# Decoder kernel: causal masks as 64 by 64 tiles behind the scores, and the sorted stage's layer-norm scalars made between gathers

## The chip, the cores and the metric

The kernel runs on one core of a Trainium2 chip. A core has five engines with instruction streams of their own: TensorE (PE in the rows; its weight loads are PEld), VectorE (DVE), ScalarE (ACT), GpSimd (POOL) and SyncE (SP). They meet only at semaphores. The metric is the time of one execution on the device in microseconds (us), lower is better, as the median of several executions.

## The reference

A two-layer pre-norm decoder on `x` of 64 samples, 128 positions, 128 features; a context of 77 positions per sample feeds the cross-attentions. The two parts that the change touches are the first layer's self-attention and its mixture of experts.

```python
def _L0_attn_ref(x, W_dq, W_uq, W_dkv, W_uk, W_uv, W_o):     # 16 heads of 8 features
    ...
    scores = jnp.einsum('bqhd,bkhd->bhqk', Q, K) / math.sqrt(D_K)
    causal = jnp.tril(jnp.ones((Sx, Sx), dtype=bool))
    scores = jnp.where(causal, scores, -jnp.inf)
    attn = jax.nn.softmax(scores, axis=-1)
    out = jnp.einsum('bhqk,bkhd->bqhd', attn, V).reshape(Bx, Sx, N_HEADS * D_K)
    return out @ W_o

def _L0_ffn_ref(x, Wg, W1, W2, W3):                          # 8 experts, two per position
    ...
    topk_scores, topk_idx = jax.lax.top_k(scores, TOP_K)
    gate = jax.nn.silu(jnp.einsum('td,ehd->teh', xt, W1))
    up = jnp.einsum('td,ehd->teh', xt, W2)
    y = jnp.einsum('teh,edh->ted', gate * up, W3)
    ...
```

## The kernel before, in words

The program runs the sub-layers one after the other: self-attention (names begin with `a_`), cross-attention (`x_`), the sorted experts (`f_`), then the second layer's three. All 64 samples stay in on-chip memory between them.

**Self-attention** (`self_attention`). `run_slots` goes over the samples as a pipeline: in one slot each engine does, in an order that is written out by hand, one step of each of up to eight samples (TURN, PROJECT, SCORE, SHIFT, WEIGH, VALUE, LAST, OUT). A loop body holds four slots. The 16 heads lie as 4 strips of 32 rows, so a score matmul uses a quarter of TensorE's rows (the operands are `32x128`), and four strips write four accumulation banks `ps_s[0..3]`, each 128 x 512: four heads of 128 columns. These same four banks are used twice in a slot. In the first half they take the *natural* scores, queries on the partitions, from which VectorE takes each row's maximum (L512). In the second half they take the *shifted* scores, keys on the partitions, with the maximum already taken off the queries (`q_shift`); ScalarE makes the exponentials of them (L421).

The causal mask is a matmul: the identity `ident16` (bf16) times a 128 x 128 mask of 0 and -1e30, repeated over the four heads of a bank, adds it into the bank. Before, this opens each bank, and the scores accumulate on top:

```python
nc.tensor.matmul(bank[:, :].rearrange("p (t k) -> p t k", t=GROUP), c.ident16[:, :],
                 mask[:, :].unsqueeze(1).broadcast_to([P, GROUP, P]), start=True, stop=False)
```

On TensorE a slot is, in order: four query masks, each waiting for the exponential that last read its bank (`exp_done`); scores (L317); the output projection of another sample (L351); the query projection (L340); four transposes (L362); the values (L373, in tiles of 32 columns); four key masks (`opened`), each waiting for its bank's maxima (`max_done`); a transpose of the next input (L383); the shifted scores (L333); a transpose (L391); the key projection (L340); the value projection (L398); four transposes (L405). On ScalarE a slot is: signed queries (L431), L437, L442, exponential of bank 0, L449, exponential 1, signed keys (L456), exponential 2, L464, exponential 3, L471.

**Sorted experts** (`sparse_experts`). Positions have been sorted by expert into 135 blocks of 128 rows. `run_blocks` runs them as a pipeline, eight blocks to a loop body, with 13 passes of the loop; what comes ahead and behind is written out straight. TensorE makes gate and up products (L1269) and the down product, VectorE copies each block's result out (`f_yo`, L1418), SP sends it to memory. POOL's part is not a loop: over the 64 samples, in groups of EACH = 4, it waits until the blocks that a sample can need have been made, and gathers that sample's two sets of rows with two indirect transfers (`f_yg`, L1338); VectorE adds them to `x` and takes the statistics. `scalars_of_four` turns the statistics of four samples into the scale and shift of the next layer norm: 16 short dependent POOL instructions (L193 to L222).

Of the kernel before, what the change touches and what calls it, by code (L numbers as in the profile page):

```python
# [22 lines left out]
P = 128  # L23
# [3 lines left out]
GROUPS = 4  # L27
GROUP = 4
STRIP = 32
EPS = 1e-5  # L30
MASKED = -1e30
UNROLL = 4
# [216 lines left out]
def self_attention(c, scale):  # L249
# [7 lines left out]
    with ctx:  # L257
# [37 lines left out]
        def strip(t):  # L295
            return slice(STRIP * t, STRIP * t + STRIP)

        def upto(sl, n):

            return min(n, B) if sl.fixed else n  # L300

        @block.tensor
        def _(pe):
            def masked(bank, mask):
                nc.tensor.matmul(bank[:, :].rearrange("p (t k) -> p t k", t=GROUP), c.ident16[:, :],
                                 mask[:, :].unsqueeze(1).broadcast_to([P, GROUP, P]), start=True, stop=False)

            def scores(at):
                s, u = at
                for g in range(GROUPS):  # L310
                    wait(pe, exp_done, (s + SCORE - WEIGH - 1) * GROUPS + g + 1)
                    masked(ps_s[g], c.mask_q)
                pe.wait_ge(q_ready, s + 1)
                pe.wait_ge(k_ready, s + 1)
                for j in range(GROUP):
                    for g in range(GROUPS):
                        ins = nc.tensor.matmul(ps_s[g][:, j * P:j * P + P], q[strip(g), u, j, :], k[strip(g), u, j, :],  # L317
                                               start=False, stop=j == GROUP - 1)
                ins.then_inc(nat_ps, 1)

            def opened(sl, at):
                s, u = at
                last = GROUPS * upto(sl, s + WEIGH - SCORE + 1)
                for g in range(GROUPS):
                    pe.wait_ge(max_done, last - GROUPS + g + 1)
                    masked(ps_s[g], c.mask_k)

            def shifted(at):
                s, u = at
                pe.wait_ge(shift_ready, s + 1)  # L330
                for j in range(GROUP):
                    for g in range(GROUPS):
                        ins = nc.tensor.matmul(ps_s[g][:, j * P:j * P + P], k[strip(g), u, j, :], q_shift[strip(g), u % 2, j, :],  # L333
                                               start=False, stop=j == GROUP - 1)
                ins.then_inc(sT_ps, 1)

            def project(at, w):
                s, u = at
                for g in range(GROUPS):
                    ins = nc.tensor.matmul(ps_qk[:, g * P:g * P + P], w[:, g, :], xT[:, u % 2, :], start=True, stop=True)  # L340
                return ins

            def slot(sl):
                projected = sl.step(PROJECT)
                if at := sl.step(SCORE):
                    scores(at)
                if at := sl.step(OUT):
                    s, u = at
                    pe.wait_ge(oT_ready, s + 1)
                    wait(pe, v_ready, upto(sl, s + OUT - PROJECT))  # L350
                    nc.tensor.matmul(ps_y, oT[:, :], c.w["a0_o"][:, :], start=True, stop=True).then_inc(y_ps, 1)  # L351
                if projected:
                    s, u = projected
                    pe.wait_ge(xT_ready, s + 1)
                    wait(pe, k_ready, s)
                    project(projected, c.a0_q).then_inc(q_ps, 1)
                if at := sl.step(SHIFT):
                    s, u = at
                    pe.wait_ge(pad_ready, s + 1)
                    wait(pe, o_ready, s + SHIFT - VALUE)  # L360
                    for g in range(GROUPS):
                        ins = nc.tensor.transpose(ps_z[:, g * P:g * P + P],  # L362
                                                  pad[:, u % 2, g, :, :].rearrange("p t r -> p (t r)"), c.ident[:, :])
                    ins.then_inc(pad_ps, 1)
                if at := sl.step(VALUE):
                    s, u = at
                    pe.wait_ge(exp_done, (s + 1) * GROUPS)
                    pe.wait_ge(v_ready, s + 1)
                    wait(pe, oz_ready, s)
                    for n in range(HEADS):  # L370
                        j, g = divmod(n, GROUPS)
                        h = GROUP * g + j
                        ins = nc.tensor.matmul(ps_o[strip(g), j * P:j * P + P], v1[:, u, h, :], e[:, u % 2, h, :],  # L373
                                               start=True, stop=True)
                    ins.then_inc(o_ps, 1)
                if at := sl.step(WEIGH):
                    opened(sl, at)
                if at := sl.step(TURN):
                    s, u = at
                    pe.wait_ge(xn_ready, s + 1)  # L380
                    wait(pe, v_ready, s - 1)
                    wait(pe, x_done, s + TURN - LAST)
                    nc.tensor.transpose(ps_x, xn[:, u % 2, :], c.ident[:, :]).then_inc(xT_ps, 1)  # L383
                if at := sl.step(WEIGH):
                    shifted(at)
                if at := sl.step(LAST):
                    s, u = at
                    pe.wait_ge(o_ready, s + 1)
                    wait(pe, xT_ready, upto(sl, s + LAST - TURN + 1))
                    wait(pe, x_done, s)  # L390
                    nc.tensor.transpose(ps_oT, o[:, u % 2, :], c.ident[:, :]).then_inc(oT_ps, 1)  # L391
                if projected:
                    s, u = projected
                    pe.wait_ge(q_ready, s + 1)
                    project(projected, c.a0_k).then_inc(k_ps, 1)
                    wait(pe, xT_ready, upto(sl, s + PROJECT - TURN + 1))
                    wait(pe, oT_ready, s + PROJECT - LAST + 1)
                    nc.tensor.matmul(ps_v, xT[:, u % 2, :], c.a0_v[:, :], start=True, stop=True).then_inc(v_ps, 1)  # L398
                if at := sl.step(VALUE):
                    s, u = at  # L400
                    pe.wait_ge(oz_ready, s + 1)
                    pe.wait_ge(shift_ready, upto(sl, s + VALUE - SHIFT + 1))
                    wait(pe, o_ready, s)
                    for j in range(GROUP):
                        ins = nc.tensor.transpose(ps_z[:, j * P:j * P + P], oz[:, j * P:j * P + P], c.ident[:, :])  # L405
                    ins.then_inc(z_ps, 1)
            run_slots(pe, slot, B, LAG)
# [5 lines left out]
        def _(act):  # L413
            act.wait_ge(made, 1)

            def exponential(at, g):
                s, u = at
                if g == 0:
                    act.wait_ge(sT_ps, s + 1)
                    wait(act, o_ps, s - 1)  # L420
                nc.scalar.activation(e[:, u % 2, GROUP * g:GROUP * g + GROUP, :],  # L421
                                     ps_s[g][:, :].rearrange("p (t q) -> p t q", t=GROUP),
# [79 lines left out]
        def _(dve):  # L502
# [4 lines left out]

            def maxima(at):
                s, u = at
                dve.wait_ge(nat_ps, s + 1)  # L510
                for g in range(GROUPS):
                    nc.vector.tensor_reduce(nmax[:, GROUP * g:GROUP * g + GROUP],  # L512
                                            ps_s[g][:, :].rearrange("p (t k) -> p t k", t=GROUP),
                                            AX.X, ALU.max, negate=True).then_inc(max_done, 1)
# [7 lines left out]
            def slot(sl):  # L522
# [16 lines left out]
                if at := sl.step(SHIFT):  # L539
                    s, u = at  # L540
                    dve.wait_ge(pad_ps, s + 1)
                    wait(dve, sT_ps, s - 1)
                    nc.vector.tensor_tensor(q_shift[:, u % 2, :, :], q[:, u, :, :].bitcast(F32), grouped(ps_z),
                                            ALU.add).then_inc(shift_ready, 1)
                if scored:
# [14 lines left out]
                    dve.wait_ge(x_done, s + 1)  # L560
                    nc.vector.bn_stats(c.stats[:, s, :], c.x[:, s, :]).then_inc(stats_done, 1)
                if projected:
                    wait(dve, sT_ps, projected[0] - 3)
                    parts(projected, 1, k, k_signed, k_ready)
                if at := sl.step(VALUE):
                    s, u = at
# [570 lines left out]
def sparse_experts(c):  # L1137
# [13 lines left out]
    with ctx:  # L1151
# [169 lines left out]
        def _(pool):  # L1321
# [4 lines left out]
                                                 None).then_inc(late, 16)  # L1326
            nc.gpsimd.memset(act_in[:, :, H:3 * P], 0.0).then_inc(padded, 1)
            for i in range(B):
                if i % EACH == 0 and i >= 2 * EACH:
                    pool.wait_ge(added, i - EACH)  # L1330
                    scalars_of_four(c, pool, scaled, rated, i - 2 * EACH, four, False, True)
                if i % EACH == 0:
                    for k in range(4):
                        pool.wait_ge(sent[k], 16 * len(range(k, done_by(i // EACH), 4)))
# [1276 lines left out]
def constants():  # L2611
# [1 line left out]
    r = np.arange(P)  # L2613
    strip = r % STRIP
    block = (strip[:, None] // HD == np.arange(GROUP)).astype(np.float32)
    later = np.where(r[None, :] > r[:, None], MASKED, 0.0)
    return {
        "ident": np.eye(P, dtype=np.float32), "a0_ident16": np.eye(P).astype(bf),
        "a0_mask_q": later.astype(bf), "a0_mask_k": later.T.astype(bf),
        "tri4": triangles(4),  # L2620
        "block": block,
        "ones_row": np.ones((1, P), np.float32),
# [100 lines left out]
```

## Time and profile before

| | |
|---|---|
| median of 3 runs | 3234.41 us (3226.0 to 3237.09) |
| the profiled execution | 3263.05 us, of which the span from first to last instruction 3260.9 us |
| mean granted TensorE clock | 0.958 of full speed |
| busy share of the span | PE 88%, PEld 73%, DVE 69%, ACT 61%, POOL 55% |

The profiled execution is one more execution; its own time stands beside its span, because sums made from its rows belong to it and not to the median. Busy shares are means over six sub-layers with different limits.

### The profile page before, as it was taken

The numbers are of one execution on the slowest core, as the hardware profiler recorded it, in microseconds if no ns is written. First come the engines' busy times: TensorE is split into PE (matmuls) and PEld (weight loads), VectorE is DVE, ScalarE is ACT, GpSimd is POOL, SyncE is SP. The second block draws the span as 40 slices with busy tenths as digits, with TensorE's granted clock in tenths as the row PEclk, the third lists the DMA queues.
The fourth block names the chain that finished last, engine by engine and source line by source line (L and its number), as shares of the span: only waits on it lengthen the run. The fifth ranks groups of instructions, "written<-read, shape, count | busy, mean of one in ns | idle before, by whom it ended". The sixth has DMA issues, their size and how long they took to land. (4 is left out here: it accounts for less than half of the span.)

```text
span 3260.9 us, 77410 instructions
## 1 busy us (share of the span) xinstructions
PE 2876.7 (88%) x24966; PEld 2373.3 (73%) x24967; DVE 2258.3 (69%) x4939; ACT 1998.5 (61%) x4307; POOL 1809.3 (55%) x3200
## 2 busy tenths in 40 slices
PE   5999999799999999959897799997589999999996
PEld 4666666588888888858786577776367777777775
DVE  4777777467666766545554699997777878787643
ACT  3555555466666666534443466665487777777762
POOL 2223232255666666624555677774576868676752
PEclk9999999799999999979999899998599999999998
DMA  4444444200000000022222100000000000000000
GB/s 131 138 134 122 128 137 134 78 2 6 13 13 13 13 12 13 16 82 76 73 73 67 36 0 0 0 0 1 1 1 5 5 8 5 8 5 8 8 5 10
DMA packets 205069, 128.65 MB, mean 39 GB/s; under 512 B 14256, under 2 KB 197528, under 8 KB 204184
## 3 DMA queue, kind: packets, MB, share of 16 engines
q1 hardware_dynamic: 196632, 108.57, 11.8%
q0 software_dynamic: 8192, 16.79, 1.8%
q8 instruction: 156, 2.56, 0.3%
q14 instruction: 89, 0.73, 0.1%
HBM read 34.82 MB, written 90.51 MB: 38 GB/s over the span
## 5 line engine op out<-in xcount | busy, mean ns | idle before, releaser
L1547 POOL TENSOR_TENSOR a_qk<-a_qkv 128x2048 f32<-128x2048 f32 x64 | 235.3, 3676 | 58.4 <-ACT a_qkv L1522 54.4
L1480 PE MATMUL a_ps_s<-a_qk,w_ident 128*128 128x256 f32 x1024 | 238.3, 387 | 27.5 <-POOL a_qk L1547 27.3
L960 POOL TENSOR_TENSOR x_p<-x_p,x_rz 128x1232 f32<-128x1232 f32 x64 | 143.9, 2248 | 170.8 <-DVE x_rz L1069 170.8
L1480 PEld LDWEIGHTS a_ps_s<-a_qk,w_ident 128*128 128x128 f32 x1024 | 193.2, 194 | 57.3 <-issue 23.0
L199 POOL TENSOR_TENSOR a_four<-stats 128x4 f32<-128x4 f32 (+1 forms) x47 | 9.6, 204 | 384.3 <-DVE stats L529 272.4
L1529 ACT ACTIVATE a_r<-a_o,w_a_rows 128x128 f32<-128x128 f32 x512 | 220.9, 523 | 2.1 <-DVE a_o L1579 2.1
L1338 POOL DMA_INDIRECT f_yg<-f_rows_out,f_index x128 | 122.8, 960 | 176.3 <-DVE f_yo L1418 159.0
L2196 POOL TENSOR_TENSOR x_sq<-x_e 128x1232 f32<-128x1232 f32 x64 | 143.3, 2240 | 129.1 <-DVE x_t_sq L2355 128.9
L512 DVE TENSOR_REDUCE a_nmax<-a_ps_s 128x4 f32<-128x512 f32 x256 | 159.0, 684 | 41.8 <-PE a_ps_s L317 41.8
L421 ACT ACTIVATE a_e<-a_ps_s 128x512 f32<-128x512 f32 x256 | 153.0, 602 | 24.0 <-PE a_ps_s L333 24.0
L1076 DVE TENSOR_REDUCE x_top<-x_ps_s 128x16 f32<-128x1232 f32 x64 | 91.3, 1426 | 109.0 <-PE x_ps_s L700 108.9
L2074 ACT ACTIVATE x_pT<-x_ps_s 77x512 f32<-77x512 f32 x256 | 142.7, 591 | 34.2 <-PE x_ps_s L1951 33.9
L1498 PEld LDWEIGHTS a_ps_y<-w_a_o,a_r 128*128 128x128 f32 x1024 | 123.9, 196 | 51.9 <-issue 34.7
L837 ACT ACTIVATE x_uu_hi<-x_ps_u 128x308 fp32r<-128x308 f32 x256 | 102.0, 424 | 92.8 <-PE x_ps_u L700 92.8
L2177 POOL TENSOR_TENSOR x_d<-x_d,x_g 128x1232 f32<-128x1232 f32 x64 | 144.0, 2249 | 16.8 <-ACT x_g L2136 16.8
L1951 PE MATMUL x_ps_s<-w_ident,x_d 128*77 128x128 f32 x1024 | 146.1, 281 | 7.5 <-DVE x_d L2338 7.3
L1498 PE MATMUL a_ps_y<-w_a_o,a_r 128*128 128x128 f32 x1024 | 131.9, 283 | 23.0 <-DVE x L1594 23.0
L1569 DVE TENSOR_TENSOR a_ev<-a_ps_e,a_qkv 128x2048 f32<-128x2048 f32 x64 | 146.0, 2281 | 5.6 <-ACT a_ps_e L1536 4.3
L1951 PEld LDWEIGHTS x_ps_s<-w_ident,x_d 128*77 128x77 f32 x1024 | 125.1, 153 | 31.3 <-issue 22.0
L854 ACT ACTIVATE x_pT<-x_ps_s 77x512 f32<-77x512 f32 x256 | 140.5, 595 | 10.9 <-PE x_ps_s L758 9.2
L1575 DVE TENSOR_REDUCE a_ps_e<-a_ev 128x128 f32<-128x2048 f32 x64 | 143.1, 2235 | 0.0
L991 POOL DMA_INDIRECT f_rows_in<-f_xr,f_where x120 | 121.0, 1008 | 39.6 <-issue 29.0
(559 smaller groups left out, 9749.3 us busy)
## 6 DMA issues: line engine op xcount, KB each, us to landing
f_rows_in<-a_zeros SPq DMA_DIRECT2D x31, 1088.0 KB, 5.4
f_rows_out<-a_zeros SPq DMA_DIRECT2D x31, 1088.0 KB, 8.8
f_xin<-f_rows_in SPq DMA_DIRECT2D x135, 64.0 KB
f_rows_out<-f_yo SPq DMA_DIRECT2D x135, 64.0 KB
out<-x SPq DMA_DIRECT2D x16, 256.0 KB
f_raw<-in_late_f SPq DMA_DIRECT2D x2, 1408.0 KB, 6.0
w_ctx<-in_ctx SPq DMA_DIRECT2D x1, 2464.0 KB
f_rows_in<-f_xr,f_where POOLq DMA_INDIRECT x128
```

The source lines that it names most:

```text
L421: nc.scalar.activation(e[:, u % 2, GROUP * g:GROUP * g + GROUP, :], ps_s[g][:, :].rearrange("p (t q) -> p t q", t=GROUP), ACT.Exp, scale=s ...
L512: nc.vector.tensor_reduce(nmax[:, GROUP * g:GROUP * g + GROUP], ps_s[g][:, :].rearrange("p (t k) -> p t k", t=GROUP), AX.X, ALU.max, negat ...
L960: nc.gpsimd.tensor_tensor(wide, wide, rz[:, :].unsqueeze(2).broadcast_to([P, HEADS, K]), ALU.mult).then_inc(p_ready, 1)
L1480: ins = nc.tensor.matmul(ps_s[u % 2][:, 0:HEADS * HEADS], c.ident[:, :], qk[:, u % 2, k, :, :], start=k == 0, stop=k == HD - 1)
L1498: ins = nc.tensor.matmul(ps_y[:, 0:D], r[:, u % 2, k, :, :], c.w["a1_o"][:, k, :], start=k == 0, stop=k == HD - 1)
L1529: ins = nc.scalar.activation(r[:, u % 2, :, :, a], o[:, u % 2, :, :].rearrange("p h d -> p d h"), ACT.Copy, scale=c.w["a1_rows"][:, a:a + 1])
L1547: nc.gpsimd.tensor_tensor(qk[:, u % 2, :, :, :], qkv[:, u, 0, :, :].unsqueeze(3).broadcast_to(full), qkv[:, u, 1, :, :].unsqueeze(2).broad ...
L1569: nc.vector.tensor_tensor(ev[:, :, :, :], weights_of(u).unsqueeze(2).broadcast_to(n), qkv[:, u, 2, :, :].unsqueeze(1).broadcast_to(n), ALU ...
L1575: nc.vector.tensor_reduce(sums_of(u), ev[:, :, :, :], AX.X, ALU.add).then_inc(sums_done, 1)
L1951: ins = nc.tensor.transpose(ps_s[0:K, r, j * P:j * P + P], d[:, spread % RING, r, j, :], c.ident[:, :])
L2177: nc.gpsimd.tensor_tensor(wide, wide, g[:, a, b, :].unsqueeze(2).broadcast_to([P, HEADS, K]), ALU.mult).then_inc(dg_ready, 1)
L2196: nc.gpsimd.tensor_tensor(sq[:, :, :], e[:, s % 2, :, :], e[:, s % 2, :, :], ALU.mult).then_inc(sq_ready, 1)
```

## The change

**Masks.** The mask tensors become `[128, 2, 128]`: partition half, then which half of the output rows. The masks of two banks are now four matmuls: for output half `n` and operand half `rows`, the 64 x 64 corner of the identity is the stationary operand, and 512 columns stream through. Contraction half `rows` serves bank `2 * pair + rows`, so that the four matmuls of a pair use the four 64 x 64 quarters of the array. The masks stand behind the scores: the scores open the banks (`start` at the first head), the masks are added on top. The semaphores `nat_ps` and `sT_ps` count pairs of banks, so VectorE's maxima and ScalarE's exponentials wait twice per slot. `opened` is gone: all maxima are waited for once, ahead of the shifted scores, and all four exponentials once, ahead of the natural scores. The two mask inputs hold twice as many numbers.

**Scalars.** In POOL's walk over the samples `scalars_of_four` moves from ahead of a group's first gather to between its second and third sample. The statistics that it waits for and works on are the same.

```diff
         def _(pe):
-            def masked(bank, mask):
-                nc.tensor.matmul(bank[:, :].rearrange("p (t k) -> p t k", t=GROUP), c.ident16[:, :],
-                                 mask[:, :].unsqueeze(1).broadcast_to([P, GROUP, P]), start=True, stop=False)
+            def masked(mask, ready):
+                for pair in range(2):
+                    for n in range(2):
+                        for rows in range(2):
+                            out = ps_s[2 * pair + rows][half(n), :].rearrange("p (t k) -> p t k", t=GROUP)
+                            ins = nc.tensor.matmul(out, c.ident16[half(rows), half(rows)],
+                                                   mask[half(rows), n, :].unsqueeze(1).broadcast_to([HALF, GROUP, P]),
+                                                   start=False, stop=True)
+                    ins.then_inc(ready, 1)
 
             def scores(at):
                 s, u = at
-                for g in range(GROUPS):
-                    wait(pe, exp_done, (s + SCORE - WEIGH - 1) * GROUPS + g + 1)
-                    masked(ps_s[g], c.mask_q)
+                wait(pe, exp_done, (s + SCORE - WEIGH) * GROUPS)
...
-                                               start=False, stop=j == GROUP - 1)
-                ins.then_inc(nat_ps, 1)
-
-            def opened(sl, at):
+                                         start=j == 0, stop=False)
+                masked(c.mask_q, nat_ps)
+
+            def shifted(sl, at):
                 s, u = at
-                last = GROUPS * upto(sl, s + WEIGH - SCORE + 1)
-                for g in range(GROUPS):
-                    pe.wait_ge(max_done, last - GROUPS + g + 1)
-                    masked(ps_s[g], c.mask_k)
-
-            def shifted(at):
-                s, u = at
+                pe.wait_ge(max_done, GROUPS * upto(sl, s + WEIGH - SCORE + 1))
                 pe.wait_ge(shift_ready, s + 1)
...
+                masked(c.mask_k, sT_ps)
...
             def exponential(at, g):
                 s, u = at
+                if g % 2 == 0:
+                    act.wait_ge(sT_ps, 2 * s + 1 + g // 2)
                 if g == 0:
-                    act.wait_ge(sT_ps, s + 1)
...
             for i in range(B):
-                if i % EACH == 0 and i >= 2 * EACH:
-                    pool.wait_ge(added, i - EACH)
-                    scalars_of_four(c, pool, scaled, rated, i - 2 * EACH, four, False, True)
+                if i % EACH == 2 and i >= 2 * EACH:
+                    pool.wait_ge(added, i - 2 - EACH)
+                    scalars_of_four(c, pool, scaled, rated, i - 2 - 2 * EACH, four, False, True)
```

On TensorE, in the first slot of the self-attention's loop, the instructions from the values to the transpose behind the shifted scores stand so before (`a_ps_s` are the four banks; each row is one or several instructions, a `REGISTER_ALU` works out what a wait compares with):

```order
L373 MATMUL a_ps_o<-a_e,a_v 32x128 x16
L325 ISA
L305 MATMUL a_ps_s<-w_a_mask_k,w_a_ident 128x512
L325 REGISTER_ALU
L305 MATMUL a_ps_s<-w_a_mask_k,w_a_ident 128x512
L325 REGISTER_ALU
L305 MATMUL a_ps_s<-w_a_mask_k,w_a_ident 128x512 x2
L380 REGISTER_ALU
L383 MATMUL a_ps_misc<-w_ident,a_xn 128x128
L330 REGISTER_ALU
L333 MATMUL a_ps_s<-a_q_shift,a_k 128x128 x16
L391 MATMUL a_ps_misc<-w_ident,a_o 128x128
```

and so in the changed kernel:

```order
L375 MATMUL a_ps_o<-a_e,a_v 32x128 x16
L380 REGISTER_ALU
L383 MATMUL a_ps_misc<-w_ident,a_xn 128x128
L331 REGISTER_ALU
L332 REGISTER_ALU
L335 MATMUL a_ps_s<-a_q_shift,a_k 128x128 x16
L313 MATMUL a_ps_s<-w_a_mask_k,w_a_ident 64x512 x8
L391 MATMUL a_ps_misc<-w_ident,a_o 128x128
```

Four full-size masks ahead of the transpose are gone, and eight of quarter size stand behind the shifted scores, ahead of the transpose L391 and the key projection.

On POOL, in the sorted experts (`f_`), the start of the walk over the samples stands so before; each sample has two gathers:

```order
L1327 MEMSET f_act 128x2x32
L1338 DMA f_yg<-f_rows_out,f_index 128x128 x16
L199 TENSOR_TENSOR f_four<-stats 128x4
L200 TENSOR_TENSOR f_four<-stats 128x4
L201 TENSOR_TENSOR f_four<-stats 128x4
```

and so in the changed kernel:

```order
L1329 MEMSET f_act 128x2x32
L1340 DMA f_yg<-f_rows_out,f_index 128x128 x20
L200 TENSOR_TENSOR f_four<-stats 128x4
L201 TENSOR_TENSOR f_four<-stats 128x4
L202 TENSOR_TENSOR mean<-f_four,powers 128x4
```

The sixteen instructions of the scalars stand four gathers later, and so in every group.

## Rows read from the trace of the kernel before

**Rows 1.** The page's first line: the span of the profiled execution.

```profile
span 3260.9 us, 77410 instructions
```

**Rows 2.** Stretches: start:end, length, busy PE, PEld, DVE, ACT, POOL; clock, DMA, GB/s.

```profile
20.00:61.00 41.00, 24.66 (x168) 18.07 (x168) 20.75 (x58) 12.64 (x33) 13.49 (x50) 1.00 0.62 167
61.51:568.00 506.49, 477.29 (x6013) 349.96 (x6013) 384.26 (x1107) 300.61 (x648) 137.71 (x530) 1.00 0.45 126
2340.00:2400.00 60.00, 48.35 (x457) 36.64 (x458) 49.26 (x69) 46.94 (x101) 40.02 (x30) 0.79 0.01 1
```

**Rows 3.** Timeline of one self-attention slot: start, duration, engine, instruction [idle before, releaser].

```profile
301.65 0.39 PE L305 MATMUL a_ps_s<-w_a_mask_q,w_a_ident 128*128 128x512 bf16 x1 [0.27 <-ACT a_e L421]
301.97 0.67 PE L317 MATMUL a_ps_s<-a_k,a_q 32*128 32x128 f32 x16
302.56 0.49 PE L351 MATMUL a_ps_misc<-w_a_o,a_oT 128*128 128x128 f32 x2
302.69 2.48 DVE L512 TENSOR_REDUCE a_nmax<-a_ps_s 128x4 f32<-128x512 f32 x4 [0.65 <-PE a_ps_s L317]
...
304.31 1.08 PE L373 MATMUL a_ps_o<-a_e,a_v 128*32 128x128 f32 x32
...
305.33 1.04 PE L305 MATMUL a_ps_s<-w_a_mask_k,w_a_ident 128*128 128x512 bf16 x4
...
306.20 0.27 PE L383 MATMUL a_ps_misc<-w_ident,a_xn 128*128 128x128 f32 x1
306.40 0.67 PE L333 MATMUL a_ps_s<-a_q_shift,a_k 32*128 32x128 f32 x16
...
307.00 0.33 PE L391 MATMUL a_ps_misc<-w_ident,a_o 128*128 128x128 f32 x1
...
307.12 0.60 ACT L421 ACTIVATE a_e<-a_ps_s 128x512 f32<-128x512 f32 x1 [0.33 <-PE a_ps_s L333]
307.17 1.06 PE L340 MATMUL a_ps_qk<-a_xT,a_wk 128*128 128x128 f32 x8
...
308.26 0.78 ACT L456 ACTIVATE a_signed_k<-a_ps_qk,w_a_split 128x512 fp32r<-128x512 f32 x1
...
310.24 0.39 PE L305 MATMUL a_ps_s<-w_a_mask_q,w_a_ident 128*128 128x512 bf16 x1 [0.27 <-ACT a_e L421]
```

**Rows 4.** Groups by line and shape, 100 to 500 us: xcount | busy, mean ns | idle.

```profile
L373 PE MATMUL a_ps_o<-a_e,a_v 128*32 128x128 f32 x1472 | 49.7, 276 | 0.0
L317 PE MATMUL a_ps_s<-a_k,a_q 32*128 32x128 f32 x748 | 31.3, 283 | 0.0
```

**Rows 5.** Timeline of VectorE over the first turn of the experts' loop.

```profile
1497.99 0.28 DVE L1418 COPY f_yo<-f_ps_y 128x128 f32<-128x128 f32 x1
...
1500.89 0.28 DVE L1418 COPY f_yo<-f_ps_y 128x128 f32<-128x128 f32 x1
```

**Rows 6.** Timeline of POOL and VectorE around a later turn of that loop.

```profile
1552.01 0.21 POOL L199 TENSOR_TENSOR f_four<-stats 128x4 f32<-128x4 f32 x1
...
1557.45 0.20 POOL L222 TENSOR_TENSOR shift<-f_four,powers 128x4 f32<-128x4 f32 x1
...
1558.37 1.07 POOL L1338 DMA_INDIRECT f_yg<-f_rows_out,f_index  x1 [0.72 <-DVE f_yo L1418]
...
1559.93 0.28 DVE L1418 COPY f_yo<-f_ps_y 128x128 f32<-128x128 f32 x1
...
1562.26 0.94 POOL L1338 DMA_INDIRECT f_yg<-f_rows_out,f_index  x1 [0.30 <-issue]
...
1564.19 0.52 DVE L1407 TENSOR_TENSOR f_act<-f_sg,f_ps_u 128x352 f32<-128x352 f32 x1 [3.98 <-PE f_ps_u L1269]
...
1564.83 0.28 DVE L1418 COPY f_yo<-f_ps_y 128x128 f32<-128x128 f32 x1
```

**Rows 7.** Waits in the experts, 1435 to 1807 us: waiting, awaited: total, times, longest.

```profile
ACT f_x_hi L1312 <- remote: 21.1, 12, 3.0
```

**Rows 8.** Timeline of POOL behind the loop, in the straight tail.

```profile
1774.74 0.95 POOL L1338 DMA_INDIRECT f_yg<-f_rows_out,f_index  x1 [2.00 <-DVE f_yo L1418]
```

More of the change, by code:

```diff
@@ L29 @@
 STRIP = 32
+HALF = 64
 EPS = 1e-5
@@ L296, in strip, with half @@
             return slice(STRIP * t, STRIP * t + STRIP)
+        def half(t):
+            return slice(HALF * t, HALF * t + HALF)
         def upto(sl, n):
@@ L316, in scores @@
                     for g in range(GROUPS):
-                        ins = nc.tensor.matmul(ps_s[g][:, j * P:j * P + P], q[strip(g), u, j, :], k[strip(g), u, j, :],
-                                               start=False, stop=j == GROUP - 1)
-                ins.then_inc(nat_ps, 1)
-            def opened(sl, at):
+                        nc.tensor.matmul(ps_s[g][:, j * P:j * P + P], q[strip(g), u, j, :], k[strip(g), u, j, :],
+                                         start=j == 0, stop=False)
+                masked(c.mask_q, nat_ps)
+            def shifted(sl, at):
                 s, u = at
-                last = GROUPS * upto(sl, s + WEIGH - SCORE + 1)
-                for g in range(GROUPS):
-                    pe.wait_ge(max_done, last - GROUPS + g + 1)
-                    masked(ps_s[g], c.mask_k)
-            def shifted(at):
-                s, u = at
+                pe.wait_ge(max_done, GROUPS * upto(sl, s + WEIGH - SCORE + 1))
                 pe.wait_ge(shift_ready, s + 1)
@@ L332, in shifted @@
                     for g in range(GROUPS):
-                        ins = nc.tensor.matmul(ps_s[g][:, j * P:j * P + P], k[strip(g), u, j, :], q_shift[strip(g), u % 2, j, :],
-                                               start=False, stop=j == GROUP - 1)
-                ins.then_inc(sT_ps, 1)
+                        nc.tensor.matmul(ps_s[g][:, j * P:j * P + P], k[strip(g), u, j, :], q_shift[strip(g), u % 2, j, :],
+                                         start=j == 0, stop=False)
+                masked(c.mask_k, sT_ps)
             def project(at, w):
@@ L375, in slot @@
                     ins.then_inc(o_ps, 1)
-                if at := sl.step(WEIGH):
-                    opened(sl, at)
                 if at := sl.step(TURN):
@@ L384, in slot @@
                 if at := sl.step(WEIGH):
-                    shifted(at)
+                    shifted(sl, at)
                 if at := sl.step(LAST):
@@ L509, in maxima @@
                 s, u = at
-                dve.wait_ge(nat_ps, s + 1)
                 for g in range(GROUPS):
+                    if g % 2 == 0:
+                        dve.wait_ge(nat_ps, 2 * s + 1 + g // 2)
                     nc.vector.tensor_reduce(nmax[:, GROUP * g:GROUP * g + GROUP],
@@ L541, in slot @@
                     dve.wait_ge(pad_ps, s + 1)
-                    wait(dve, sT_ps, s - 1)
+                    wait(dve, sT_ps, 2 * (s - 1))
                     nc.vector.tensor_tensor(q_shift[:, u % 2, :, :], q[:, u, :, :].bitcast(F32), grouped(ps_z),
@@ L562, in slot @@
                 if projected:
-                    wait(dve, sT_ps, projected[0] - 3)
+                    wait(dve, sT_ps, 2 * (projected[0] - 3))
                     parts(projected, 1, k, k_signed, k_ready)
@@ L2615, in constants @@
     block = (strip[:, None] // HD == np.arange(GROUP)).astype(np.float32)
-    later = np.where(r[None, :] > r[:, None], MASKED, 0.0)
+    row = HALF * np.arange(2)[:, None] + r[:, None, None] % HALF
+    behind, ahead = (np.where(hidden, MASKED, 0.0).astype(bf) for hidden in (r > row, r < row))
     return {
         "ident": np.eye(P, dtype=np.float32), "a0_ident16": np.eye(P).astype(bf),
-        "a0_mask_q": later.astype(bf), "a0_mask_k": later.T.astype(bf),
+        "a0_mask_q": behind, "a0_mask_k": ahead,
         "tri4": triangles(4),
```

## The prediction

> **What bounds the kernel now.** I read the page first (busy shares), then a table of stretches, then the timeline of one slot of the self-attention, then the timeline of the experts' loop at its turns, since the change touches those two stages alone. Outside them nothing is edited.
>
> *Self-attention.* Its steady part has TensorE busy 477.29 of 506.49 us at granted clock 1.00, which is the upper of its two levels, 2.4 GHz [rows 2]. One slot lasts from one last query mask to the next, 301.65 to 310.24, 8.59 us [rows 3]; 506.49 / 8.59 is 59, so every slot there has that length, and I count 60. The reader should see a closed circle. The last query mask waits for the last exponential (0.27 behind ACT). From it TensorE runs without a real gap: scores 301.97, output projection 302.56, values 304.31, key masks 305.33, transpose 306.20, shifted scores 306.40, transpose 307.00, key projection 307.17. When that has ended, ScalarE makes the signed keys at 308.26, then two exponentials and a copy, and the next last mask starts at 310.24 [rows 3]. So 6.61 us are TensorE's (301.65 to 308.26) and 1.98 ScalarE's. The circle has a second branch: the first exponential starts at 307.12, and behind it on ScalarE stand a copy and another exponential ahead of the signed keys; both branches reach 308.26 within hundredths. VectorE's four maxima end at 305.17 [rows 3], which the key masks, free to start only behind the values, barely feel.
>
> The first three query masks lie beside the exponentials that ScalarE still makes; only the last one is on the circle.
>
> *Experts.* At the loop's first turn, VectorE's copies of two blocks lie 2.90 us apart (1497.99, 1500.89) [rows 5]; at a later turn 4.90 (1559.93, 1564.83) [rows 6]. Ahead of the later one, POOL makes scalars from 1552.01 to 1557.65; the gathers that fell due meanwhile then run back to back, the first at 1558.37 and the last of four at 1562.26, just when the engines re-enter the loop. VectorE's product at 1564.19 has waited 3.98 us, put down to TensorE's gate and up products [rows 6], which had ended well over two us before. At the first turn there are no scalars yet and no such run of gathers. I count the slow turns by one row: a wait of ScalarE for something remote, 12 times in the stage, up to 3.0 us [rows 7]; the loop's 13 passes have 13 ends, and the first is the quick one.
>
> **The change part by part: self-attention.** Taken off the circle: the last query mask, 0.32 (301.65 to 301.97), and the four key masks, 0.87 (305.33 to 306.20) [rows 3]; 1.19 together. The other three query masks lay in a wait and give nothing.
>
> Put on it: two sets of eight masks. A full-width matmul of 512 columns follows another at 0.22: four, with the transpose behind them, take 0.87. If four quarter tiles run together, a set is two rounds of 0.22, 0.44. It ends with a change from 512 columns to another shape; the last query mask, which ends so, takes 0.32 instead of 0.22 [rows 3], so 0.10 more: 0.54. Entering the quarter tiles takes the place of the change that the scores already make (scores to output projection 0.59, shifted scores to transpose 0.60) and costs nothing further; this is why I take a value near the middle of the bounds below. No row shows the first weights of a set, nor the transpose L383 as the first full-width matmul behind the values; I set 0.15 a slot aside, about what the change of 0.10 and half as much again would be. Sum: 2 x 0.54 + 0.15 = 1.23 against 1.19, **+0.04 a slot, +2 us** in 60.
>
> Bounds. Below: leaving costs nothing extra and nothing is set aside, 0.88 against 1.19, -0.31 a slot, -18 us. Above, as long as four tiles do run together: entering also costs 0.10 each time, +0.24 a slot, +14 us. That tiles run together is read from two groups: one value matmul, in a quarter of the columns, takes 276 ns, one score matmul, in a quarter of the rows, 283 [rows 4], yet 32 of the one kind take 1.08 us and 16 of the other 0.67 [rows 3]. For tiles of both half rows and half columns there is no row; I take it that they do the same.
>
> The Trainium skill ("TensorEngine Tiling (Array Packing)", Key Properties) says that a change of tiling mode, unlike a change of tile, drains TensorE, and that tiles run independently. That rule speaks against the change, which puts a third mode between scores and what follows; the rows above agree that a change costs (0.10 behind 512 columns), and by the rule alone, a drain at each end of a set, the value would be the upper bound, +14.
>
> What waits newly. `scores` now waits once for all four exponentials; behind it on TensorE stand the scores themselves, so three masks' worth of TensorE work that used to fill the wait leaves it idle for 1.2 to 1.6 us a slot, at no price. `shifted` waits for all maxima: VectorE can start the first two when the first pair's masks are in, 0.32 sooner for the missing mask and some 0.27 later for the first round, so its end keeps near 305.2, and the shifted scores move from 306.40 to about 305.85: 0.6 to spare. ScalarE's first exponential can start some 0.3 earlier than 307.12 (shifted scores 0.55 earlier, one round of masks 0.26 later), but then the signed keys wait for the key projection, which moves by +0.04; the branch through ScalarE gets slack and TensorE's decides. The larger masks add some 64 KB to inputs of many MB.
>
> **The change part by part: experts.** The scalars' sixteen instructions, 5.64 us, move four gathers later. The first two samples' gathers of a group then go when their blocks are made, as at the first turn; the scalars run across the turn; and the gathers held back by them, again four, bunch up in the middle of a pass instead of at its turn. If the bunch at the turn is what makes it 4.90 instead of 2.90, 12 turns give 2.0 each: **-24 us**. In the straight tail a run of gathers back to back jams nothing that I can see, and POOL has time to spare there (it waits 2.00 us before the gather at 1774.74 [rows 8]); with the scalars later, some of their 5.64 us [rows 6] leave that shade. I take **+2**, between 0 and 5.6.
>
> The Trainium skill ("Runtime: NRT & Kernel Launch", Instruction fetch mechanics) says that a taken branch to code outside the window held stops an engine until the code has been fetched. By that alone each turn would cost the same whatever POOL does, and the move would give 0; the first turn at 2.90 speaks against it. This is the second rival below.
>
> **Sum.** +2 - 24 + 2 = -20. The profiled execution, 3263.05 with span 3260.9 [rows 1], would come to 3243. It is 28.6 us above the median of 3234.41; I carry the difference over, with 3214 for the median. I note that 28.6 is close to what the 12 turns lose: recording may itself make the turns dearer, and then less is there to win.
>
> **The rivals.** A change of 0.3%, 9.7 us, is about what the measurement tells from none.
>
> *A, the forecast, 0.50:* self-attention even, the turns' stall goes: 3214, own range 3203 to 3226.
>
> *B, the stall stays, 0.23:* it is the code's fetch, or it moves with the bunch, or it exists only when recorded. For it: the turn is where the delay sits, and the bunch of four is no shorter after the change. Against it: 2.90 at the first turn. +2 and +2: 3238.
>
> *C, both gain, 0.11:* the lower bound of the masks, -18, with -22: 3194.
>
> *D, quarter tiles run two at a time, 0.08; the other side:* for instance because the two that share a bank take turns. Each set then has two more rounds, 4 x 0.22 a slot, +53 us; with -22, 3265. It decides from 0.37 us a slot on (22 / 60). Against it: the value matmuls, four of which share a bank, at 1.08 for 32. Speaking for it: no row for this tile. All eight one after another would be +158.
>
> *E, the clock, 0.03:* TensorE's new idle time lets the granted clock fall. A stretch with TensorE busy 48.35 of 60 us had 0.79; but one with 24.66 of 41.00, where the self-attention begins, had 1.00 [rows 2]. At 0.79, 477 us of work become 604: some 3340.
>
> The last 0.05 are mixtures.
>
> **How the numbers follow.** The likeliest is A, 3214. The range, 3190 to 3246, reaches from 4 below C to 8 above B (half way from the +2 of the masks to their upper bound of +14 is +6, and the tail's own bound gives the rest), and leaves out D, E and most of the mixtures. Faster by over 0.3% (below 3224.7): most of A, 0.46, C, 0.11, together 0.57. Same: B, some of A, 0.27. Slower: D, E, B with the masks' upper bound, 0.16.
>
> **What would show it.** In the self-attention: slots of 8.6 us; the wait of TensorE's masks for the exponentials gone and one of 1.2 to 1.6 us in front of the scores in its place; a new short wait of the signed keys for the key projection; the two rounds of a set 0.22 apart. Slots of 9.4 would be D, 8.3 C. In the experts: copies at every turn 2.9 apart, the remote wait gone, the bunch of gathers in mid-pass. Turns still near 4.9 would be B, and would make the prediction wrong.

## The result and the profile after

The change makes the kernel slower: 3287.49 us (3281.67 to 3294.41) against 3232.01 (3226.0 to 3237.09), a ratio of 1.0173 (95% interval 1.0142 to 1.0205), where 3214 was forecast, in a range of 3190 to 3246. One of the four executions of full_behind_idle (below) took 5603.98 us, the others 3332.74 to 3341.42, and stands in no ratio.

The stretches of the kernel after (columns as in [rows 2]): the self-attention's first eleven slots, the rest of it, one undisturbed slot, and three parts of the slot behind that.

```profile
64.19:159.78 95.59, 80.34 (x1205) 61.35 (x1205) 70.86 (x204) 56.02 (x121) 24.20 (x94) 0.98 0.38 106
159.78:620.00 460.22, 393.65 (x5318) 304.23 (x5318) 317.78 (x907) 245.37 (x529) 113.96 (x436) 0.90 0.42 118
294.58:303.14 8.56, 7.21 (x110) 5.52 (x110) 6.61 (x20) 5.10 (x12) 5.41 (x24) 1.00 0.48 135
303.37:305.20 1.83, 1.83 (x29) 1.35 (x30) 1.06 (x3) 0.14 (x1) 1.40 (x4) 0.98 0.00 0
305.20:308.90 3.70, 3.70 (x44) 3.08 (x42) 3.34 (x8) 0.78 (x1) 2.51 (x9) 0.55 0.22 62
308.90:313.49 4.59, 3.28 (x44) 2.44 (x40) 2.11 (x10) 4.00 (x10) 0.70 (x4) 1.00 1.03 285
```

The granted clock, 1.00 through the stage before [rows 2], is 0.90 now, and it is not low evenly: 1.00 over a whole slot, then 0.55 over 3.70 us of the next, near the lower level (0.5, 1.2 GHz), and 1.00 again. The timeline of TensorE over both slots, to be held against [rows 3]:

```profile
294.62 0.67 PE L325 MATMUL a_ps_s<-a_k,a_q 32*128 32x128 f32 x16 [1.35 <-ACT a_e L422]
295.22 0.63 PE L313 MATMUL a_ps_s<-w_a_mask_q,w_a_ident 64*64 64x512 bf16 x8
295.78 0.49 PE L353 MATMUL a_ps_misc<-w_a_o,a_oT 128*128 128x128 f32 x2
296.10 1.06 PE L342 MATMUL a_ps_qk<-a_xT,a_wq 128*128 128x128 f32 x8
297.00 0.60 PE L364 MATMUL a_ps_z<-w_ident,a_pad 128*128 128x128 f32 x4
297.53 1.08 PE L375 MATMUL a_ps_o<-a_e,a_v 128*32 128x128 f32 x32
...
303.37 0.67 PE L325 MATMUL a_ps_s<-a_k,a_q 32*128 32x128 f32 x16 [1.54 <-ACT a_e L422]
```

```profile
304.53 0.49 PE L353 MATMUL a_ps_misc<-w_a_o,a_oT 128*128 128x128 f32 x2
304.85 1.65 PE L342 MATMUL a_ps_qk<-a_xT,a_wq 128*128 128x128 f32 x8
306.30 1.06 PE L364 MATMUL a_ps_z<-w_ident,a_pad 128*128 128x128 f32 x4
307.29 1.67 PE L375 MATMUL a_ps_o<-a_e,a_v 128*32 128x128 f32 x32
```

The first slot does what was forecast: the eight masks of a side take 0.56 us (295.22 to 295.78), where eight one after another would take 1.76 (an estimate, at the prediction's 0.22 each), and the slot takes 8.56 us instead of 8.59. Ahead of its scores TensorE waits 1.35 us for the last exponential, and 1.54 at a turn of the loop; this wait is called the idle stretch from here on. In the second slot, which has the same program, the query projection takes 1.65 us instead of 1.06, the transposes 1.06 instead of 0.60, the values 1.67 instead of 1.08, and the slot comes to 10.2. Taking a slot from the end of one sample's last exponential to the next, 29 of the first 59 slots are so prolonged, by 47.3 us together. The number is not fixed: in masks_only (below), whose program is the same in this stage, it is 37.

At nine of the 13 turns of the experts' loop VectorE's copies are 2.98 us apart after the change (as in [rows 5, 6]), where the forecast had 2.9:

```profile
1601.19 0.28 DVE L1420 COPY f_yo<-f_ps_y 128x128 f32<-128x128 f32 x1
1604.17 0.28 DVE L1420 COPY f_yo<-f_ps_y 128x128 f32<-128x128 f32 x1
```

That looks like a gain against the 4.90 of [rows 6]. But another profiled execution of the unchanged kernel (before_again, below) has turns of 2.84 to 2.94 and a span of 3229.9, and the last exponential of its self-attention ends at 592.5 us; in the kernel after it ends at 641.1. Behind that point the two take 2637.4 and 2639.2 us. So the loss lies in the self-attention, and the experts give nothing.

### The profile page after: what moved, and what is told of

The parts are those of the page before. It is cut to its first block and busy times, and to the rows that moved or that the text cites. A ratio compares the mean times of both kernels' runs of the same rounds, so it can differ in the third digit from the quotient of the medians.

```text
span 3280.3 us, 78377 instructions
## 1 busy us (share of the span) xinstructions
PE 2861.0 (87%) x25478; PEld 2384.1 (73%) x25479; DVE 2261.3 (69%) x4939; ACT 2002.9 (61%) x4307; POOL 1811.4 (55%) x3200
## 5 line engine op out<-in xcount | busy, mean ns | idle before, releaser
L2076 ACT ACTIVATE x_pT<-x_ps_s 77x512 f32<-77x512 f32 x256 | 142.3, 591 | 33.2 <-PE x_ps_s L1953 32.7
L432 ACT ACTIVATE a_signed_q<-a_ps_qk,w_a_split 128x512 fp32r<-128x512 f32 x64 | 49.8, 778 | 165.6 <-PE a_ps_qk L342 165.6
L993 POOL DMA_INDIRECT f_rows_in<-f_xr,f_where x120 | 121.0, 1009 | 39.5 <-issue 28.6
```

## The experiments

Every ratio is to the kernel before on the same chip. Two theories to begin with: TensorE's idle stretch ahead of the scores brings the clock down (1), or the quarter tiles do (2). Theories 3 and 4 are put in the expectation of quarter_twice_k, 5 and 6 in that of quarter_twice.

**One half of the change at a time.** masks_only puts the scalars back, scalars_only is the kernel before with its scalars moved:

```diff
-                if i % EACH == 2 and i >= 2 * EACH:
...
+                if i % EACH == 0 and i >= 2 * EACH:
...
```

> Only the masks change; the scalars stand ahead of a group's first gather as before. Both theories of the loss put it into the self-attention, so this kernel should lose it all: some 50 us there (29 slots of 10.2 instead of 8.6 us). What it tells apart is the turn of the experts' loop. If the turns' delay (4.9 instead of 2.9 us, 12 times) is in every execution, this kernel is 22 us slower than the whole change: 3309. If it is there only when the execution is recorded, the timed runs give the same as the whole change, 3280 to 3290, and only the profiled one is some 22 us longer.

> Only the scalars move; the masks stay whole and in front. Self-attention slots 8.59 us. If the turns' delay is in every execution: 3232 - 22 = 3210. If it is there only when recorded: 3230 to 3237 in the timed runs, and the profiled execution near 3240 instead of 3263, with turns of 2.98 us.

masks_only: 3290.88, ratio 1.0167 (1.0152 to 1.0182); scalars_only: 3235.61, 0.9998 (0.9989 to 1.0007). The masks are the whole loss, the moved scalars nothing. The profiled execution of masks_only does not fit its expectation: it was to be some 22 us longer than the others, and its 3295.34 is 4.5 above the median. Its timeline at a turn, POOL and VectorE:

```profile
1612.28 1.07 POOL L1340 DMA_INDIRECT f_yg<-f_rows_out,f_index  x1 [0.72 <-DVE f_yo L1420]
1613.66 0.96 POOL L1340 DMA_INDIRECT f_yg<-f_rows_out,f_index  x1 [0.31 <-issue]
1613.94 0.28 DVE L1420 COPY f_yo<-f_ps_y 128x128 f32<-128x128 f32 x1
1614.93 0.95 POOL L1340 DMA_INDIRECT f_yg<-f_rows_out,f_index  x1 [0.30 <-issue]
1616.18 0.94 POOL L1340 DMA_INDIRECT f_yg<-f_rows_out,f_index  x1 [0.30 <-issue]
1616.92 0.28 DVE L1420 COPY f_yo<-f_ps_y 128x128 f32<-128x128 f32 x1
```

The same four gathers, back to back across the turn, as in [rows 6], and the turn takes 2.98. The bunch does not delay it.

**before_again**, the kernel before unchanged.

> The kernel before once more, unchanged, for another recorded execution. If the turns of 4.9 us in the experts' loop belong to this code when it is recorded, its span is again near 3260 and the turns again 4.9. If they were a matter of that one execution, the span is 3230 to 3240 and the turns 2.8 to 3.0.

One execution, 3232.05, span 3229.9:

```profile
1551.36 0.28 DVE L1418 COPY f_yo<-f_ps_y 128x128 f32<-128x128 f32 x1
1554.20 0.28 DVE L1418 COPY f_yo<-f_ps_y 128x128 f32<-128x128 f32 x1
```

Turns of 2.84, though the code is the same and this execution was recorded too: the 4.90 belonged to that one execution. What made it so is not known.

**Filling the idle stretch.** fill, fill_one (one round of the loop instead of three) and fill_quarter (quarter tiles instead) put matmuls ahead of the scores, whose results the scores overwrite:

```diff
+                for g in range(3):
+                    wait(pe, exp_done, (s + SCORE - WEIGH - 1) * GROUPS + g + 1)
+                    nc.tensor.matmul(... ps_s[g] ..., c.ident16[:, :], ... c.mask_q ..., start=True, stop=True)
                 wait(pe, exp_done, (s + SCORE - WEIGH) * GROUPS)
```

> The whole change, and in the wait ahead of the scores three full-size matmuls of 512 columns into the first three banks, each behind that bank's exponential, as three of the four query masks stood before; the scores then overwrite them, so they change nothing that is computed. Theory 1 (TensorE's idle 1.5 us ahead of the scores makes the granted clock fall behind it): the clock is 1.00 again, slots are 8.56 to 8.6 us, 3230 to 3240. Theory 2 (the masks in quarter tiles, sixteen of them a slot, bring the clock down): half of the slots stay at 10.2, near 3287.

> The whole change with one full-size filler instead of three, at the start of the idle stretch (behind the exponential of bank 0, long done), which leaves some 1.1 us idle. It costs no slot anything at the full clock. Theory 3: a little more work and a shorter stretch keep the clock at 1.00, 3230 to 3240. Theory 4: the clock still falls in some slots, 3245 to 3285.

> The whole change, with the idle stretch ahead of the scores filled by quarter tiles alone: behind the second exponential six rounds of four into the first two banks, 1.3 us, later overwritten by the scores (a full-width matmul of 8 columns ahead of them carries the wait). TensorE is then as busy as with the three full-size fillers, with no idle stretch. Theory 4 (quarter tiles do not hold the clock as full ones do, whatever the busy rows say): the clock falls in some slots, some 3250 to 3300. Theory 3 (idle time and work alone): clock 1.00 and slots of 8.6 us, 3230 to 3240.

**Other masks behind the scores, the stretch left idle.** full_behind puts four full-size masks a side in the place of the quarter tiles; k_whole does so for the key mask only; quarter_twice_k and quarter_twice add the quarter masks twice, for the key mask or for both; full_behind_idle is full_behind with an exponential more.

```diff
+            def whole(mask, ready):                                    # k_whole; in full_behind and full_behind_idle this is `masked`
+                for g in range(GROUPS):
+                    ins = nc.tensor.matmul(... ps_s[g] ..., c.ident16[:, :], ... mask ..., start=False, stop=True)
...
-                    for n in range(2):                                 # quarter_twice, quarter_twice_k
+                    for m in range(2 * times):
+                        n = m % 2
...
+                if g == GROUPS - 1:                                    # full_behind_idle
+                    nc.scalar.activation(spare[:, u % 2, :, :], ... ps_s[g] ..., ACT.Exp, scale=scale)
```

> The whole change, but the masks behind the scores are four full-size matmuls of 128 x 512 a side, no quarter tiles. The wait ahead of the scores stays empty. A side then costs 4 x 0.22 + 0.10 us instead of 0.58 at the full clock, so a slot 9.3 to 9.4 us undisturbed: +46 to +48 us. Theory 1 (the idle time): the clock falls in about as many slots as in the whole change, another 40 to 50 us, 3320 to 3335. Theory 2 (the quarter tiles): no fall, 3275 to 3285.

> The whole change with the key mask added twice (the outcome is the same, since -2e30 hides as well as -1e30): 24 quarter tiles a slot instead of 16, two rounds of 0.22 us more, so an undisturbed slot of 9.0 us, the length that full-size masks gave, with the same idle 1.35 us ahead of the scores. Theory 3 (it is how much TensorE does between two of these idle stretches: 7.2 us a slot are too little, 7.7 enough): clock 1.00, slots 9.0, some 3262 to 3272. Theory 4 (quarter tiles, four at once, do not count for the clock as full ones do): the clock falls in about half of the slots as in the whole change, 3300 to 3330.

> The whole change with both masks added twice: 32 quarter tiles a slot, idle stretch of 1.35 us as before, undisturbed slots of about 9.45 us, +52 us against the kernel before. Theory 5 (the clock goes by what TensorE does over a stretch; the idle 1.35 us and quarter tiles in the place of full ones each take from it, and only both together bring it down): it falls as often as with 16 or 24 quarter tiles, 3320 to 3345. Theory 6 (the length of the slot decides, 9.04 being a length at which it stays up by chance, 8.56 and 8.99 not): no reason for a fall at 9.45; if none, 3280 to 3290.

> The whole change with quarter tiles for the query mask and four full-size matmuls for the key mask: undisturbed slots of 8.8 us, +13 us. Theory 5: half of the quarter tiles are gone, so the clock falls in fewer slots than 29 of 60, anything from none (3243 to 3250) to some 15 (3275). Theory 6: no forecast from the tiles; falls in about half of the slots (3290) would speak for it.

> Full-size masks behind the scores, no quarter tiles, and a second exponential of the last bank into an unused tile ahead of the real one, which makes the idle stretch 0.64 us longer, 2.0 us, and the slot 9.7 us: +65 us undisturbed. Theory 5: idle time alone brings the clock down once there is enough of it, so it falls here though there are no quarter tiles, 3320 to 3350. If quarter tiles are needed for a fall: clock 1.00, 3292 to 3302.

All of them in one table. The idle time ahead of the scores is TensorE's wait in the timeline (without the 0.19 of a loop turn); the slot is an undisturbed one; prolonged counts, among the first 59, those that are 1.2 us or more longer; the clock is that of 100 to 560 us.

| | median, us | quarter tiles a slot | idle, us | slot, us | clock | prolonged | ratio (interval) |
|---|---|---|---|---|---|---|---|
| after | 3287.49 | 16 | 1.35 | 8.56 | 0.90 | 29 | 1.0173 (1.0142 to 1.0205) |
| quarter_twice_k | 3318.84 | 24 | 1.35 | 8.99 | 0.89 | 36 | 1.0255 (1.0238 to 1.0273) |
| k_whole | 3322.31 | 8 | 1.35 | 8.82 | 0.92 | 27 | 1.0277 (1.0255 to 1.0300) |
| full_behind | 3270.46 | 0 | 1.35 | 9.04 | 1.00 | 1 | 1.0102 (1.0087 to 1.0118) |
| quarter_twice | 3297.69 | 32 | 1.35 | 9.42 | 0.99 | 4 | 1.0199 (1.0177 to 1.0221) |
| full_behind_idle | 3341.28 | 0 | 1.84 | 9.52 | 0.93 | 26 | 1.0320 (1.0289 to 1.0352) |
| fill | 3234.78 | 16 | 0.27 + 0.26 | 8.56 | 1.00 | 0 | 0.9994 (0.9985 to 1.0003) |
| fill_one | 3256.33 | 16 | 1.13 | 8.56 | 1.00 | 1 | 1.0084 (1.0065 to 1.0102) |
| fill_quarter | 3231.40 | 28 | 0.57 | 8.56 | 1.00 | 0 | 0.9997 (0.9984 to 1.0009) |

fill_quarter's filler was 12 quarter tiles, 0.84 us, not the six rounds of four that its expectation speaks of, so it leaves 0.57 us idle. The idle stretch of fill (in two parts), and the longer one of full_behind_idle:

```profile
302.81 0.39 PE L322 MATMUL a_ps_s<-w_a_mask_q,w_a_ident 128*128 128x512 bf16 x1 [0.27 <-ACT a_e L426]
303.46 0.67 PE L329 MATMUL a_ps_s<-a_k,a_q 32*128 32x128 f32 x16 [0.26 <-ACT a_e L426]
```

```profile
303.66 0.67 PE L323 MATMUL a_ps_s<-a_k,a_q 32*128 32x128 f32 x16 [1.84 <-ACT a_e L424]
```

The rows on which the clocks rest, each the stretch 100 to 560 us, of full_behind, quarter_twice, full_behind_idle and fill in this order:

```profile
100.00:560.00 460.00, 389.02 (x5169) 304.50 (x5158) 332.18 (x960) 262.47 (x560) 123.55 (x478) 1.00 0.44 122
```

```profile
100.00:560.00 460.00, 393.06 (x6060) 292.42 (x6062) 317.31 (x912) 250.34 (x529) 121.15 (x468) 0.99 0.42 117
```

```profile
100.00:560.00 460.00, 375.36 (x4591) 290.09 (x4590) 297.82 (x855) 254.08 (x540) 110.71 (x429) 0.93 0.39 108
```

```profile
100.00:560.00 460.00, 429.83 (x6063) 309.66 (x6051) 350.39 (x1011) 273.71 (x591) 128.51 (x496) 1.00 0.47 131
```

Theory 2 falls: 16 quarter tiles with the stretch filled leave the clock at 1.00 (fill), so do more of them (fill_quarter, quarter_twice nearly), and it falls without any (full_behind_idle). Theory 4, that they count for less, rested on quarter_twice_k against full_behind; quarter_twice, with the most of them behind the scores, is hardly prolonged, and k_whole, with half of them, about as often as the change. Theory 6, the slot's length alone, falls by fill: 8.56 us as in the change.

Theories 3 and 5 missed in part. Theory 3 held where the stretch was made shorter (fill_one, fill_quarter, y_first below), but by it quarter_twice_k was to keep its clock at 1.00, and 36 slots were prolonged. Theory 5 held for full_behind_idle, but it forecast many prolonged slots for quarter_twice, which has 4, and some 15 at most for k_whole, which has 27.

What is shown is that the fall needs the idle stretch: with the same masks and the same slot of 8.56 us the clock stays at 1.00 with 1.13 us idle (fill_one), with 0.57 (fill_quarter) and with 0.27 + 0.26 (fill). It is not only that these add matmuls: y_first (below) shortens the stretch to 0.95 us with work that was there already, in slots of 8.50 us, and none is prolonged. full_behind and quarter_twice speak against theory 1 as first put: the stretch of 1.35 us alone does not do it. What else decides is open. With 1.35 us idle the clock falls often in slots of 8.56, 8.82 and 8.99 us and hardly in those of 9.04 and 9.42; this may be what TensorE does in the rest of the slot, or the length of the slot together with the idle stretch, as the step from 36 falls at 8.99 us to 1 at 9.04 suggests. No run changes the one without the other; full_behind_idle too has both a longer stretch and a longer slot.

fill_one costs 0.8% with the self-attention at full clock. Its cross-attention takes 818.8 us from TensorE's first instruction to the last, in before_again 798.9; the clock there (1000 to 1300 us, fill_one and then before_again) is 0.97 instead of 1.00:

```profile
1000.00:1300.00 300.00, 284.44 (x2442) 253.72 (x2440) 198.26 (x416) 185.68 (x394) 187.87 (x320) 0.97 0.04 12
```

```profile
1000.00:1300.00 300.00, 289.75 (x2564) 258.38 (x2563) 206.16 (x435) 196.12 (x419) 195.44 (x326) 1.00 0.04 13
```

Nothing was edited there; it is not explained. k_whole's cross-attention takes 818.7 us, at 0.98, so some 20 us of its loss do not belong to the self-attention; its count of slots does.

**Moving the output projection.** y_first and y_first_fill put it ahead of the scores; y_late_fill and before_y_late behind the key projection of the slot before:

```diff
...
                     project(projected, c.a0_k).then_inc(k_ps, 1)
+                if at := sl.step(LAST):
+                    s, u = at
+                    pe.wait_ge(oT_ready, s + 1)
+                    wait(pe, v_ready, upto(sl, s + LAST - PROJECT))
+                    nc.tensor.matmul(ps_y, oT[:, :], c.w["a0_o"][:, :], start=True, stop=True).then_inc(y_ps, 1)
...
```

> The whole change with the output projection moved ahead of the scores, into the idle stretch; it must wait for the last sample's value copy on ScalarE, which ends some 0.7 us ahead of the scores, so the stretch is cut in two pieces of about 0.85 and 0.2 us. It leaves the circle: an undisturbed slot of 8.2 to 8.3 us, 18 us less in 60. Theory 3: with 7.2 us of work in 8.25 the clock stays up, 3212 to 3222. Theory 4: it falls in some slots, 3230 to 3270.

> The same, with the three fillers: two ahead of the output projection, one behind it. Both theories: the clock stays at 1.00 and the slot at 8.2 to 8.4 us; 3210 to 3225, faster than both kernels.

> The whole change with three full-size fillers, and the output projection moved off the circle to behind the key projection of the slot before (it no longer waits for a value copy, as it did in the earlier move). A slot loses its 0.33 us: 8.2 to 8.3 us, 3212 to 3222 if the clock stays at 1.00, by both theories.

> The kernel before, whole masks in front, scalars where they were, with the output projection moved in the same way. Its circle holds the projection too, so a slot should lose 0.33 us as well: 8.26 us, 3212 to 3222. If the other branch of the circle, through the first exponential, holds it at 8.59, nothing: 3233 to 3237.

y_first: 3232.08, 1.0003 (0.9994 to 1.0012), slots 8.50, clock 1.00, no slot prolonged with 0.95 us idle. y_first_fill: 3241.57, 1.0024 (1.0015 to 1.0033), slots 8.71, not followed further. y_late_fill: 3232.88, 0.9999 (0.9989 to 1.0009), slots 8.50. before_y_late: 3220.74, 0.9969 (0.9956 to 0.9981), slots 8.37, faster than both kernels. So the three with the masks behind missed the slots of 8.2 to 8.4 us that were expected, and the one with the masks in front came near its 8.26. With the masks behind, a wait for VectorE now lies on the circle, as the timeline of y_late_fill shows:

```profile
300.78 2.48 DVE L520 TENSOR_REDUCE a_nmax<-a_ps_s 128x4 f32<-128x512 f32 x4 [0.67 <-PE a_ps_s L313]
...
302.40 1.08 PE L374 MATMUL a_ps_o<-a_e,a_v 128*32 128x128 f32 x32
303.19 0.28 DVE L543 TENSOR_TENSOR x<-x,a_ps_misc 128x128 f32 x1
...
303.61 0.30 PE L382 MATMUL a_ps_misc<-w_ident,a_xn 128*128 128x128 f32 x1
```

The transpose L382 waits for the addition L543 (the bank that the one writes is the bank that the other reads), which stands behind the maxima, which wait for masks that now come after the scores. With the masks in front the maxima start sooner, and the move pays: 0.33 us off, 0.10 back for the query projection, which now stands first behind the scores.

## Why the prediction was wrong, point by point

**The step that failed** is that TensorE's work which used to fill the wait "leaves it idle for 1.2 to 1.6 us a slot, at no price". The stretch came as forecast (1.35 and 1.54). Its price is the clock: 29 falls of about 1.6 us, 47 us. That fill takes the loss back (0.9994) with the masks left as they are shows the cause; why half of the slots are spared is open. Rival E named this mechanism and missed its size: it took 0.79 over all 477 us and came to 3340, at a chance of 0.03; the clock fell in half of the slots, and the stage has 0.90. That the stage's own beginning had 1.00 with much idle time [rows 2] was no evidence for steady slots.

**The masks' own price was right.** +0.04 a slot was forecast; 8.56 instead of 8.59 was measured, -0.03, with 0.19 more at each loop turn, every fourth slot (fill). The last exponential of fill's self-attention ends at 593.7 us, before_again's at 592.5. Four quarter tiles do run together: quarter_twice_k has eight more a slot, and its slot is 0.43 us longer. So rival D is wrong, and that its time of 3265 is nearer than mine is luck. The upper bound, a drain at each end of a set by the rule of the Trainium skill ("TensorEngine Tiling (Array Packing)", Key Properties), did not come. The scores take 0.60 us to the masks behind them (294.62 to 295.22), as they took 0.59 to the output projection before [rows 3].

**The experts' -24 was wrong**, by its source: a difference between turns of one execution, laid to the bunch of gathers that stood next to it. masks_only has that bunch at 2.98. scalars_only puts the move at 0 (0.9989 to 1.0007), the +2 of the tail included. The doubt was in the text (28.6 us above the median, about what the turns lose), and went into rival B at 0.23; it should have carried the forecast, since an execution 28.6 us shorter is unlikely to hold 24 us of the same delay. Recording as such was not what made the turns dear, as the text there supposed: before_again was recorded as well. The Trainium skill's rule on taken branches ("Runtime: NRT & Kernel Launch", Instruction fetch mechanics) gave 0 for the move, as measured; what a turn costs by it, no run here tells apart.

## What to carry to other kernels

Work on TensorE that lies in a wait may be what keeps its clock up. Before taking it out, ask what the engine does there instead, and compare the granted clock of single slots, not of the stage. A delay seen in one profiled execution whose own time stands apart from the median by that delay is not to be counted as a gain.

## What was not expected of the hardware

The clock fell in some slots and not in their neighbours with the same program and the same idle stretch (8.56 and 10.16 us by turns), and only once in the first eleven slots (0.98). In masks_only, with the same program in this stage, it fell in 37 slots and not 29. And three matmuls of 512 columns a slot whose results are thrown away took the ratio from 1.0173 to 0.9994.
